# Fixing where weight loads begin, and moving row statistics and normalisation within the solve slot

**Profile.** The page is one execution under the profiler, slowest core; times in us unless marked ns, Lnnn a source line. Parts: engine busy times, 40 slices in busy tenths (PEclk is TensorE's granted clock), DMA queues, the critical chain, the costliest instruction groups (busy, mean ns, idle before and its releaser), DMA issues.

```text
span 737.5 us, 34007 instructions
## 1 busy us (share of the span) xinstructions
PE 693.8 (94%) x15588; PEld 577.2 (78%) x15588; DVE 545.3 (74%) x1031; ACT 279.3 (38%) x504; POOL 115.4 (16%) x201
## 2 busy tenths in 40 slices
PE   8898998989999998988899999999998999999997
PEld 6687886767777777766789999997787788888875
DVE  5898865786887877877496444456897887677776
ACT  4534324524345344353294524353432311122112
POOL 4201121120210201100000010100111411222114
PEclk9999999999999999999899999999999999999999
DMA  8432100010101001010112020021230000000001
GB/s 276 140 121 70 57 8 3 7 60 4 61 4 60 5 4 60 4 61 4 60 59 85 2 97 33 1 62 57 75 120 7 4 3 3 3 4 17 16 17 72
DMA packets 16653, 33.31 MB, mean 45 GB/s; under 512 B 2048, under 2 KB 2176, under 8 KB 16512
## 3 DMA queue, kind: packets, MB, share of 16 engines
q1 hardware_dynamic: 15856, 29.95, 12.2%
q0 software_dynamic: 512, 1.05, 0.7%
q10 hardware_dynamic: 144, 0.15, 0.1%
HBM read 29.05 MB, written 2.10 MB: 42 GB/s over the span
## 4 chain that ended last, share of the span: by engine, by line
PE 80%; DVE 9%; issue 6%; ACT 2%; POOL 2%; DMA 0%; DVEq 0%; POOLq 0%; ACTq 0%
PE ps L1221 14%; PE ps L1225 12%; PE ps L1223 12%; PE ps L1613 11%; PE ps L1368 8%; PE ps L1456 7%; PE ps L1627 6%; PE ps L1255 3%; PE ps L1389 2%; PE ps L1356 2%; PE ps L1430 2%; DVE stats L822 1%; PE ps L1399 1%; POOL norm L474 1%; DVE sc L844 1%
## 5 line engine op out<-in xcount | busy, mean ns | idle before, releaser
L1221 PE MATMUL ps<-wt,a_hi 128*128 128x512 f32 x252 | 105.6, 419 | 0.7 <-issue 0.7
L1225 PE MATMUL ps<-wt,a_lo 128*128 128x512 f32 x252 | 100.8, 400 | 0.0
L1223 PE MATMUL ps<-wt,a_hi 128*128 128x512 f32 x252 | 100.0, 397 | 0.6 <-issue 0.6
L471 POOL TENSOR_SCALAR norm<-mean_var 128x1 f32<-128x1 f32 x48 | 11.9, 248 | 533.9 <-DVE mean_var L823 533.6
L1456 PEld LDWEIGHTS ps<-solve 32*32 32x32 f32 (+2 forms) x5120 | 65.0, 105 | 31.8 <-issue 23.4
L1456 PE MATMUL ps<-solve 32*32 32x64 f32 (+3 forms) x5120 | 73.0, 207 | 16.6 <-issue 10.9
L1613 PE MATMUL ps<-a_hi,wt 128*128 128x256 f32 x320 | 79.5, 288 | 1.5 <-issue 1.2
L1613 PE MATMUL ps<-a_lo,wt 128*128 128x256 f32 x320 | 79.0, 283 | 0.0
L564 ACT ACTIVATE ex<-sc 128x512 f32<-128x512 f32 x32 | 20.2, 632 | 129.0 <-DVE sc L844 129.0
L544 ACT ACTIVATE xn<-xres,norm 128x512 f32<-128x512 f32 x48 | 38.9, 813 | 65.4 <-POOL norm L477 65.4
L1613 PEld LDWEIGHTS ps<-a_hi,wt 128*128 128x128 f32 x320 | 61.2, 191 | 2.0 <-issue 1.3
(11 more groups left out here) (136 smaller groups left out, 1460.8 us busy)
## 6 DMA issues: line engine op xcount, KB each, us to landing
raw<-gate_w SPq DMA_DIRECT2D x3, 1024.0 KB, 5.3
raw<-up_w SPq DMA_DIRECT2D x3, 1024.0 KB, 5.3
raw<-down_w SPq DMA_DIRECT2D x3, 1024.0 KB, 5.4
raw<-a_wqkv SPq DMA_DIRECT2D x3, 1024.0 KB, 5.3
raw<-x_wo SPq DMA_DIRECT2D x2, 1024.0 KB, 5.8
raw<-a_wo SPq DMA_DIRECT2D x2, 1024.0 KB, 5.2
out<-xres SPq DMA_DIRECT2D x8, 256.0 KB, 2.0
xres<-x SPq DMA_DIRECT2D x1, 1280.0 KB, 11.3
```

What stands on the lines that cost most here:

```text
L1221: nc.tensor.matmul(dst, hi(k), w_hi_of(k), start=(k == 0), stop=False)
L1223: nc.tensor.matmul(dst, hi(k), w_lo_of(k), start=False, stop=False)
L1225: last = nc.tensor.matmul(dst, lo(k), w_hi_of(k), start=False, stop=(k == nk - 1))
```

**Starting point.**

| what | before |
|---|---|
| median of 3 runs | 738.18 us (734.96 to 739.35) |
| the profiled execution's own time | 739.71 us |
| its span | 737.5 us |
| busy: TensorE, weight load, VectorE, ScalarE, GpSimd | 94%, 78%, 74%, 38%, 16% |
| chain that ended last: PE, DVE, issue, ACT, POOL | 80%, 9%, 6%, 2%, 2% |
| one 1 MB weight load (gate_w), issue to landing | 5.3 us |
| instruction queue (q8) | 123 packets, 2.02 MB |

**Reference program.**

```python
def _L0_attn_ref(hidden_states, Wq, Wk, Wv, Wb, bb, Wo):
    ...
    beta = hidden_states @ Wb + bb
    q, k = _rope(q, k)
    s = jnp.einsum('bihd,bjhd->bhij', k, k) * scale
    ...
    p = e / jnp.where(denom == 0, 1.0, denom)
    L = p * beta.transpose(0, 2, 1)[..., None]
    A = L + jnp.eye(T, dtype=L.dtype)[None, None]
    u = jax.scipy.linalg.solve_triangular(A, v.transpose(0, 2, 1, 3), lower=True)
    sc = jnp.einsum('bihd,bjhd->bhij', q, k) * scale
    ...
    o = jnp.einsum('bhij,bhjd->bihd', attn, u).reshape(B, T, HID)
    return o @ Wo
...
x = x + _L0_xattn_ref(_layernorm(x, axis=-1), ctx_512, L0_xattn_Wq, L0_xattn_Wkv_expand, L0_xattn_Wout)
x = x + _L0_attn_ref(_layernorm(x, axis=-1), L0_attn_Wq, L0_attn_Wk, L0_attn_Wv, L0_attn_Wb, L0_attn_bb, L0_attn_Wo)
x = x + _L0_ffn_ref(_layernorm(x, axis=-1), ...)
```

**Change tried.** Fourteen weight loads get one more wait. Nine of them (a0k to gate1, a1k to sign) begin only once the score matmuls of a named slot are done; five (gate2, up0, up1, down0, up2) begin only once the first half of the last solve step of a named slot is done. In each solve slot the row statistics on VectorE move from ahead of the update of step 0 to behind that of step 1, and the normalisation on ScalarE moves from ahead of the copy of step 0 to behind that of step 1.

```diff
--- before.py
+++ after.py
@@ -91,6 +91,8 @@
 BESIDE_SOLVE_FROM, BESIDE_SOLVE_PLACES = TILES, 3
 
 BESIDE_F0 = [(name, i) for name in ("up2", "down1", "down2") for i in range(QUARTERS)]
+BEHIND_SCORES = {"a0k": 1, "a0v": 2, "a0o": 3, "gate0": 4, "gate1": 5, "a1k": 25, "a1v": 26, "a1o": 27, "sign": 28}
+BEHIND_SOLVE = {"gate2": 9, "up0": 10, "up1": 12, "down0": 13, "up2": 14}
 BETA_AT = 0
 CLEAR_AT = 3
 
@@ -386,6 +388,10 @@
                 if j >= 2:
 
                     sp.wait_ge(w_ready, j - 1)
+                if name in BEHIND_SCORES:
+                    sp.wait_ge(score_mm, attn_index(BEHIND_SCORES[name]) + 1)
+                if name in BEHIND_SOLVE:
+                    sp.wait_ge(solve_mm, 2 * SOLVE_STEPS * (a0_index(BEHIND_SOLVE[name]) + 1) - 1)
                 dst = raw[:, j % 2, :]
                 if name.endswith("kv"):
                     dst = dst[:, 0:1024]
@@ -625,11 +631,11 @@
                 act.wait_ge(v_ready, a + 1)
                 act.wait_ge(pv_mm, a)
                 nc.scalar.activation(LU[:, :, 0:S], heads(v_sb[:, g % 2, :]), ACT.Copy).then_inc(u0_ready, 1)
-                if normalised_here(g):
-                    normalise(g + 3)
                 next_lk(g, 0)
                 split_o(g - 1)
                 next_lk(g, 1)
+                if normalised_here(g):
+                    normalise(g + 3)
                 quant_quarter(*BESIDE_SOLVE[quarter_at(g, 1)])
                 next_lk(g, 2)
                 quant_quarter(*BESIDE_SOLVE[quarter_at(g, 2)])
@@ -1037,11 +1043,11 @@
                 if attends_late(g - 1):
                     sum_p()
                 o_norm(g - 1)
-                stats_next(g)
                 solve_step(g, 0)
                 rotate_q(g + 1)
                 split_o(g - 1)
                 solve_step(g, 1)
+                stats_next(g)
                 take_rest(g + 1)
                 quarter_beside_solve(g, 0)
                 solve_step(g, 2)
```

**Forecast.** The prediction took TensorE to bound the solve stage and subtracted 4.3 us for the order and 3.2 us for the loads from 738.2 us, giving 730.7 us, 8 times in 10 between 725.5 and 736.5.

**Outcome.** Run time went down by 1.3%.

| | before | after |
|---|---|---|
| median | 737.42 us (734.96 to 739.35, 4 runs) | 728.52 us (725.35 to 729.05, 4 runs) |
| ratio, 95% interval | | 0.9872 (0.983 to 0.9914) |
| span of the profiled execution | 737.5 us | 726.9 us |

The kernel became 1.3% faster, some 9 us. The code's lines are numbered six higher now (L1456 is L1462, L615 is L621), and two higher in the kernel with the order alone changed.

The account below looks back on a forecast made before the run.

Parts of the forecast that it names:

- The term for the loads: All fourteen weight loads: starting them at the new places wins 3.2 us net, gate2's 2.94 us stall and some smaller ones.
- smaller ones: Stalls beside loads other than gate2's, counted with its 2.94 us, less new stalls, in the 3.2 us net.
- The feared new stalls: New stalls at the loads' new places, subtracted within the 3.2 us net; no separate size given.
- The term for the order: Solve stage: moving statistics and normalisation behind the second step removes six TensorE waits for the ScalarE copy, winning about 4.3 us.
- the time to be won is what it idles: Solve stage: TensorE is busy nearly throughout, so its idle waits, 4.3 us and 7.9 us, are the time to win.
- The way to the other side: Later loads delay ScalarE's weight preparation and hold up TensorE: 1.5 us in nine slots, 13.5 against 7.5 won, giving 744.2 us.

**Why the prediction was right, with both its terms wrong.**

The prediction gave 730.7 us with a range of 725.5 to 736.5, and 728.52 us was measured. Its sum took 4.3 us from the new order of work and 3.2 us from the loads. The runs showed nothing from the first and 9.5 us from the second. That the sum came out near the measured time is luck: one term was some 4 us too large and the other some 6 us too small.

**The main cause is where the loads begin.** With the fourteen loads moved and the order left as it was, the kernel took 726.74 us, 0.9869 of before; the whole change measured 0.9872. TensorE's instructions come by DMA too, in packets of 16 KB with some 256 instructions each (123 packets for 31,176 matmuls and weight loads, 115 with 2,048 of these left out), and a load of 1 MB holds these packets up. While the load of the weight gate2 ran in the kernel before, beside the dense small matmuls of the solve, no instruction packet started for 6.35 us; the next one came as the load ended, and TensorE stood for 2.94 us with no engine to wait for. In the eight traces 64 instruction packets started between the first and the last packet of a 1 MB load that was alone on its queue, 56 of them in its last 0.8 us. Behind the last solve step wide matmuls follow, 12 of which take some 2.8 us and need 24 instructions, and there the same load stalled nothing. Over the whole run TensorE's waits for nothing shown summed to 27.0 us in the trace before and to 15.8 us with the loads alone moved.

**The term for the loads was too small by a factor of three.** The prediction took gate2's stall and a little more, less new stalls at the new places. Between the traces of the kernel before and of the one with the loads alone moved, 12.6 us apart, the slot (the work on one tile of 128 rows) with gate2's load gave 3.6 us, two stretches of the a1 stage 4.4 us, and the stretch of x0 around the load of gate0 1.6 us; these three make 9.6 us. Two things were mis-sized. The stalls in x0 and a1 (1.44, 1.09 and 1.86 us in the trace before) were there to be seen, but for all "smaller ones", net of new stalls, the sum held 0.3 us. And a lower clock followed two of the stalls: the granted clock was 0.95 in the slot with gate2's stall and 0.93 in the a1 stretch with the stall of 1.86 us, and 1.00 in both once the loads were moved. The feared new stalls did not come.

**The term for the order failed at the step "the time to be won is what it idles".** The prediction took the waits that the order removes, 4.3 us, as time won. The waits did go: with the statistics moved, step 1 of the solve started 0.92 us earlier in four of the eight slots, and in the whole change TensorE's waits for the ScalarE copy fell from 5.0 to 0.3 us over the run. But with the order alone changed the kernel took 737.17 us against 736.27, ratio 1.0023 (0.9991 to 1.0055). The whole solve stage, from the first solve matmul to the last, before and then with the order alone changed (window, length, busy us of TensorE first, granted clock third from the end):

```profile
119.54:355.09 235.55, 213.99 (x7060) 170.43 (x7060) 185.31 (x394) 99.48 (x190) 29.60 (x39) 0.99 0.09 27
```

```profile
119.93:358.06 238.13, 220.73 (x7060) 176.74 (x7060) 186.59 (x393) 100.10 (x189) 31.05 (x39) 0.96 0.08 26
```

TensorE idled 17.4 us in place of 21.6, 4.2 us less and close to the 4.3 us that the prediction had taken. But the same matmuls kept it busy 6.7 us longer, 6.0 us of that in the three slots whose granted clock fell (to 0.90, 0.90 and 0.95, from 1.00, 0.95 and 1.00), and the stage grew by 2.6 us. The same table for every pair of traces whose loads in the solve stage are the same, old order and then new:

| pair | solve stage, us | TensorE idle, us | TensorE busy, us | granted clock |
|---|---|---|---|---|
| loads as before | 235.6, 238.1 | 21.6, 17.4 | 214.0, 220.7 | 0.99, 0.96 |
| all fourteen loads moved | 229.1, 231.3 | 15.4, 13.1 | 213.7, 218.2 | 0.99, 0.97 |
| new order with the solve stage's five loads moved, against the old with all moved | 229.1, 230.0 | 15.4, 15.4 | 213.7, 214.6 | 0.99, 0.99 |
| all loads moved, half of the matmuls of the last two solve steps left out | 222.7, 224.8 | 12.8, 8.6 | 210.0, 216.3 | 0.99, 0.97 |

The stage is shorter with the new order in none of the four; each row is one execution of each kernel, and how far a stage varies between executions was not measured. What took the win back is of two kinds, in shares that differ from trace to trace. One is new waits for nothing shown, read here as waits for instructions: in the third pair all of the win went to them. An estimate says why they may come: from its first to its last solve step a slot issues 640 solve matmuls and 76 others, each with a weight load, 1,432 instructions or 5.6 packets of 256, in some 18 us; packets start at least 3.25 us apart in every trace, and 5.6 of them at that distance need 18 us. The other, and in three pairs the larger, is longer busy time at a lower clock. These are solve slots 10 and 13 with the loads moved and the old order:

```profile
179.93:208.77 28.84, 27.98 (x910) 22.33 (x909) 24.53 (x53) 13.10 (x25) 3.98 (x5) 1.00 0.12 41
...
268.28:298.96 30.68, 28.39 (x910) 22.46 (x909) 24.64 (x53) 13.21 (x25) 3.98 (x5) 1.00 0.12 38
```

and with the loads moved and the new order:

```profile
178.66:206.46 27.80, 27.80 (x909) 22.33 (x909) 24.70 (x53) 13.14 (x25) 4.12 (x5) 1.00 0.14 42
...
264.49:297.37 32.88, 30.37 (x910) 24.05 (x909) 24.87 (x53) 13.29 (x25) 4.12 (x5) 0.95 0.12 36
```

Slot 10 is 1.0 us shorter, slot 13 is 2.2 us longer. In slot 13 TensorE waits for nothing shown ahead of the query-key scores in both orders, 1.42 us with the old and 1.69 us with the new. With the new order it is then granted the lower of its two clocks, 1.2 GHz, for a part of the slot, and the same matmuls keep it busy 30.37 us in place of 28.39: 2.0 of the 2.2 us are longer busy time. All four kernels with the new order and all matmuls show such a fall of the clock in slot 13, and neither traced kernel with the old order does. Nor is it the one profiled execution alone: the granted clock of the whole span, known for every run, is in the median 0.983 with the order alone changed and 0.987 before, 0.9855 with the whole change and 0.992 with the loads alone, and 0.9875 and 0.9925 in the pair with matmuls left out.

Why the clock falls more often with the new order stays open. The length of the wait does not decide it: a wait of 1.42 us in slot 13 was followed by a fall with the new order and the solve stage's loads moved, and by none with the old order and all loads moved. More instructions in hand did not save the win either: with half of the matmuls of the last two solve steps left out, one instruction packet less in each slot, the new order kept 2.1 us in slots 10 to 13 but lost 2.8 us in slot 14, where TensorE waited 1.0 us in both orders and the clock fell with the new one alone; the two orders measured 717.84 and 717.34 us.

**The way to the other side did not occur.** It held that later loads make ScalarE's preparation wait and cost 13.5 us. With the loads alone moved the kernel was 9.5 us faster.

The Trainium skill, "Runtime: NRT & Kernel Launch", section "Instruction fetch mechanics", states that instructions arrive in blocks of 256 by DMA; the trace agrees (123 packets of 16 KB for 31,176 matmuls and weight loads of TensorE). The same section calls the cost of crossing a block mostly hidden; beside gate2's load the trace of the kernel before differs, with 2.94 us in one stall.

**What to carry to other kernels.**

Where TensorE issues many small matmuls, read its waits for nothing shown beside the times of large loads, over the whole span, and begin loads ahead of stretches of wide matmuls. Idle time taken from TensorE is not yet time won: compare its idle time, the busy time of the same matmuls and the granted clock over the whole stage. With the order alone changed, 4.2 us less of idle time in the solve stage went with 6.7 us more of busy time. Look at the granted clock of the slots with stalls: in one slot with a wait of 1.69 us and a fall, TensorE's busy time was 2.0 us longer than without the fall.

**What was not expected of the hardware.**

- A 1 MB load held up instruction packets almost to its end: 6.35 us between two packets beside gate2, where 3.3 to 4 us are usual in the dense solve. The Trainium skill, "DMA: Bandwidth & Descriptors", section "Queues, rings and completion order", states that a DMA engine takes turns between its queues packet by packet; in the trace of the kernel before the instruction packet started only 0.27 us ahead of the load's last packets. Whether the page's packets are those that the trace counts, no run shows.
- In the solve, 128 small matmuls and their weight loads (256 instructions) run in 1.99 us, while instruction packets of 256 never started less than 3.25 us apart.
- Stalls of 1.69 and 1.86 us were followed by a granted clock of 1.2 GHz within 1 us, and the mean of the slot or stretch fell to 0.95 and 0.93. No rule for the length of the stall follows: a wait of 1.72 us, at 125.62 us in the trace before, was followed by no fall.
